# Reciprocals through scratch memory, and the edge stage taken tile by tile, in a four-layer graph kernel

**Profiler page.** How to read it: one execution, slowest core, us unless ns; L and a number is a source line. 1 busy time by engine, 2 the same in 40 slices (tenths; PEclk the granted TensorE clock), 3 DMA queues, 4 the chain that set the end, 5 groups by cost and what they waited for, 6 DMA issues and landing times. The chain is left out here.

```text
span 417.6 us, 7535 instructions; the slowest of 8 cores (415.0 to 417.6 us)
## 1 busy us (share of the span) xinstructions
PE 369.9 (89%) x2921; PEld 236.1 (57%) x2921; DVE 280.8 (67%) x445; ACT 230.6 (55%) x443; POOL 191.2 (46%) x128
## 2 busy tenths in 40 slices
PE   4778999999999999999997988877999979995880
PEld 4436676766667666676665744762434435553550
DVE  2488888988889897898984149643148941147854
ACT  2267877787777877678686528932103020027743
POOL 1265655646556464564751037306924678006200
PEclk9999999999999999999999999996999998999797
DMA  6930000000000000000000000009000000000001
GB/s 143 321 57 10 2 2 0 2 2 2 2 2 2 2 2 2 0 2 2 2 2 1 2 2 0 2 2 151 0 2 0 0 2 0 2 2 2 0 2 25
DMA packets 15141, 7.84 MB, mean 19 GB/s; under 512 B 12994, under 2 KB 14082, under 8 KB 15106
## 3 DMA queue, kind: packets, MB, share of 16 engines
q1 hardware_dynamic: 15106, 7.35, 7.7%
HBM read 7.09 MB, written 0.26 MB: 18 GB/s over the span
## 5 line engine op out<-in xcount | busy, mean ns | idle before, releaser
L771 POOL TENSOR_SCALAR st_floor_l<-st_tiles 128x1024 bf16<-128x1024 f32 x36 | 130.7, 3631 | 108.9 <-DVE st_tiles L534 108.9
L666 ACT ACTIVATE st_tiles<-st_tiles,st_neg_max 128x1024 f32<-128x1024 f32 x72 | 82.6, 1149 | 50.0 <-DVE st_neg_max L547 50.0
L534 DVE TENSOR_TENSOR st_tiles<-st_S,graph 128x1024 f32<-128x1024 f32 x72 | 85.3, 1219 | 29.2 <-PE st_S L378 29.1
L388 PEld LDWEIGHTS st_turn<-ident,st_tiles 128*128 128x128 f32 x576 | 61.5, 141 | 37.1 <-ACT st_tiles L666 35.4
L388 PE MATMUL st_turn<-ident,st_tiles 128*128 128x128 f32 x576 | 73.7, 279 | 8.1 <-ACT st_tiles L666 6.0
L673 ACT ACTIVATE turned<-st_turn 128x512 f32<-128x512 f32 x144 | 74.3, 601 | 8.9 <-PE st_turn L388 8.9
L378 PE MATMUL st_S<-st_keys,st_queries 64*128 64x512 f32 x256 | 65.3, 629 | 4.0 <-DVE st_tiles L534 4.0
L420 PEld LDWEIGHTS st_mix<-turned,x_cur 128*64 128x64 f32 x1024 | 55.9, 137 | 13.4 <-ACT turned L673 7.3
L420 PE MATMUL st_mix<-turned,x_cur 128*64 128x128 f32 x1024 | 62.6, 275 | 0.0
L547 DVE CUSTOM_DVE_ANT_0 st_tiles<-st_tiles,st_floor_e 128x1024 f32<-128x1024 f32 x36 | 43.9, 1220 | 0.1
L547 DVE CUSTOM_DVE_ANT_0 st_tiles<-st_tiles,st_floor_l 128x1024 f32<-128x1024 f32 x36 | 43.8, 1217 | 0.0
(11 more groups left out here) (206 smaller groups left out, 427.8 us busy)
## 6 DMA issues: line engine op xcount, KB each, us to landing
graph<-in_adj SPq DMA_DIRECT2D x8, 512.0 KB, 11.3
la_w<-in_L_gnn_weight SPq DMA_DIRECT2D x4, 256.0 KB, 5.8
head_w<-in_L_gnn_Wh SPq DMA_DIRECT2D x2, 256.0 KB, 6.2
turned<-in_L_gnn_weight SPq DMA_DIRECT2D x2, 256.0 KB, 6.3
x_cur<-in_x SPq DMA_DIRECT2D x2, 128.0 KB, 5.1
st_out_w<-in_L_gnn_W_out SPq DMA_DIRECT2D x1, 256.0 KB, 13.7
out<-x_cur SPq DMA_DIRECT2D x2, 64.0 KB, 1.7
out<-x_cur SPq DMA_DIRECT2D x4, 32.0 KB, 1.5
```

The lines of the kernel that those rows point to most:

```text
L388: last = pe.transpose(bank[:, at(0, j, P)], tiles[:, t % RING, at(0, g * TPH + j, P)], k["ident"][:, :])
L534: dve.tensor_tensor(tiles[:, t % RING, :], S[:, side, :], k["graph"][:, i, :], ALU.mult).then_inc(taken[side], 1)
L666: act.activation(tiles[:, t % RING, :], tiles[:, t % RING, :], ACT.Exp, bias=neg_max[:, u % 4, i:i + 1], scale=-1.0, accum_out=row_sum[:, ...
L771: pool.tensor_scalar(floor_l[:, p % 2, :], tiles[:, late(p) % RING, :], 0.0, NEG_HEADS, ALU.is_equal, ALU.mult).then_inc(floor_l_in, 1)
```

**Old kernel.**

| what | before |
|---|---|
| time, median of 3 (lowest to highest) | 419.26 us (419.12 to 419.42) |
| time of the profiled execution | 419.37 us |
| span in the trace (slowest core, core 4) | 417.6 us |
| spans of all cores | 415.0 to 417.6 us |
| TensorE busy (share of the span) | 369.9 us (89%) |
| VectorE busy | 280.8 us (67%) |
| ScalarE busy | 230.6 us (55%) |
| GpSimd busy | 191.2 us (46%) |

**Reference program.**

```python
x = _layernorm(x + _L0_gnn_ref(x, adj, ...))   # 8-head attention, then one attention head over the heads' outputs
x = _layernorm(x + _L1_gnn_ref(x, adj, ...))   # Chebyshev orders 0, 1, 2 with per-node weights
x = _layernorm(x + _L2_gnn_ref(x, adj, ..., 0))# three rounds of message passing
x = _layernorm(x + _L3_gnn_ref(x, adj, ...))   # edge attention

def gat_layer(x, graph, W, b):                 # L0, for each head and for the output
    h = x @ W
    s = jnp.einsum('bnd,bmd->bnm', h, h) * graph
    s = jnp.where(s == 0.0, NEG_INF, s)
    a = jax.nn.softmax(s, axis=2)
    return jnp.einsum('bnm,bmd->bnd', a, h) + b

# L2: three rounds
    effects = jnp.einsum('nm,bmd->bnd', adj_matrix, v)
    h = jnp.concatenate([v, effects], axis=-1)
    h = jax.nn.relu(jnp.einsum('bnk,dk->bnd', h, W1) + b1)
    v = jnp.einsum('bnk,dk->bnd', h, W2) + b2

# L3
    h = jnp.matmul(input, W)
    e = jax.nn.leaky_relu(s_src[:, :, None] + s_dst[:, None, :], negative_slope=ALPHA)   # s = h . a, halves of a
    attention = jax.nn.softmax(jnp.where(mask[None, :, :], e, NEG_INF), axis=2)
    return jax.nn.elu(jnp.matmul(attention, h))
```

**Patch.** The spread of the softmax reciprocals of heads 0 to 6 goes through scratch memory in the chip's main memory: one store of the transposed reciprocals and two loads that repeat them over 64 partitions each. The last head keeps the matmuls. In the orders one gather stands ahead of a scale. In the first passing round both hidden halves come before the news. In the last round the residual and the weights are centred ahead of time, and the norm runs in two halves. In the edge stage the values' matmuls use 64 rows, mixing goes tile by tile in groups of 2, 2, 2, 1 and 1 tiles, the mix copies stand one tile later in ScalarE's list, ScalarE computes the first two shifts and takes part of the last copies, and the final norm's statistics of the last four tiles are taken together. The rest of the diff declares tiles and semaphores.

```diff
@@ -313,6 +315,14 @@
             sync.wait_ge(late_in, 16 * LATE_LOADS)
+            for u in range(HEADS - 1):
+                wait_taken(sync, "inverse", u, 0)
+                sync.dma_start(row_scratch[u], inv_rows[:, u % 2, :]).then_inc(rows_stored, 16)
+                sync.wait_ge(rows_stored, 16 * (u + 1))
+                wait_count(sync, mixed_in, u)
+                for half in range(2):
+                    sync.dma_start(scale[at(0, half, C), :].rearrange("p (t n) -> p t n", t=TPH),
+                                   row_scratch[u, half * TPH:(half + 1) * TPH, :].unsqueeze(0).broadcast_to([C, TPH, P])).then_inc(scale_in, 16)
@@ -441,14 +451,17 @@
             def turn_inverse(u):
-                pe.wait_ge(inv_split, 2 * u + 2)
                 bank, full = bank_for("inverse", u, 0)
+                if u < HEADS - 1:
+                    pe.wait_ge(inv_in, u + 1)
+                    pe.transpose(bank[0:NT, 0:P], row_inv[:, u % 4, :], k["ident"][:, :]).then_inc(full, 1)
+                    return
+                pe.wait_ge(inv_split, 2)
                 pe.transpose(bank[0:2 * NT, 0:P], inv_parts.rearrange("p a t -> p (a t)").bitcast(F32), k["ident"][:, :]).then_inc(full, 1)
...
-                if u == 0:
-                    pe.wait_ge(pick_in, 2)
+                pe.wait_ge(pick_in, 2)
                 wait_taken(pe, "inverse", u, 0)
@@ -574,7 +587,10 @@
                         wait_filled(dve, "back", u - 1, half)
-                wait_taken(dve, "spread", u, 0)
+                if u < HEADS - 1:
+                    dve.wait_ge(scale_in, 32 * (u + 1))
+                else:
+                    wait_taken(dve, "spread", u, 0)
                 dve.tensor_tensor(mixed[:, :], mix[:, :], scale[:, :], ALU.mult).then_inc(mixed_in, 1)
@@ -694,8 +710,10 @@
                 bank, free = wait_filled(act, "inverse", u, 0)
-                if u:
-                    wait_filled(act, "spread", u - 1, 0)
+                if u < HEADS - 1:
+                    wait_count(act, rows_stored, 16 * (u - 1))
+                    act.activation(inv_rows[:, u % 2, :], bank[0:NT, 0:P], ACT.Copy).then_inc(free, 1)
+                    return
                 act.activation(inv_t[:, :], bank[0:2 * NT, 0:P], ACT.Copy).then_inc(free, 1)
@@ -785,10 +801,12 @@
-    WARM_PASSING, WARM_EDGES = 6, 4
-    EDGE_PIECES = [(0, NT // 2), (NT // 2, NT - 2), (NT - 2, NT)]
-    NORMS = [(0, NT)] + ORDER_PIECES + [(0, NT)] + EDGE_PIECES
-    AFTER_ATTENTION, AFTER_ORDERS, AFTER_PASSING, AFTER_EDGES = 0, 1, 4, 5
+    WARM_ATTENTION, WARM_PASSING, WARM_EDGES = 2, 3, 4
+    GROUPS = [(0, 2), (2, 4), (4, 6), (6, 7), (7, 8)]
+    EDGE_PIECES = [(0, 4), (4, 6), (6, 8)]
+    NORMS = [(0, NT)] + ORDER_PIECES + [(0, TPH), (TPH, NT)] + EDGE_PIECES
+    LAST = (4, NT)
+    AFTER_ATTENTION, AFTER_ORDERS, AFTER_PASSING, AFTER_EDGES = 0, 1, 4, 6
@@ -1057,16 +1091,31 @@
+            def turn_x4():
+                for p in range(2):
+                    bank, full = take_bank("x4", p)
+                    if p == 0:
+                        keep_warm(bank, WARM_PASSING)
+                    pe.wait_ge(normed, AFTER_PASSING + 1 + p)
+                    for t in range(2):
+                        last = pe.transpose(bank[:, at(0, t, P)], x_cur[:, 4 * p + 2 * t:4 * p + 2 * t + 2, :].rearrange("p a c -> p (a c)"),
+                                            k["ident"][:, :])
+                    last.then_inc(full, 1)
+
             def edge_values():
-                taken(pe, "x4")
-                pe.wait_ge(edge_w_in, 2)
+                pe.wait_ge(edge_w_in, 1)
                 places = [take_bank("dst", half) for half in range(2)]
-                for half, (bank, full) in enumerate(places):
-                    pe.matmul(bank, dst_w[:, half, :], x_pairs[:, :], start=True, stop=True).then_inc(full, 1)
+                for p in range(2):
+                    taken(pe, "x4", p)
+                    own = at(0, p, QUARTER)
+                    for half, (bank, full) in enumerate(places):
+                        last = pe.matmul(bank[:, own], dst_w[rows(half), :], x_pairs[rows(half), own], start=True, stop=True)
+                        if p == 1:
+                            last.then_inc(full, 1)
                 places = [take_bank("nat", half) for half in range(2)]
...
                     for half, (bank, full) in enumerate(places):
-                        last = pe.matmul(bank[:, at(0, t, C + 1)], x_pairs[:, at(0, t, P)], values_w[:, half, :],
+                        last = pe.matmul(bank[:, at(0, t, C + 1)], x_pairs[rows(half), at(0, t, P)], values_w[rows(half), :],
                                          start=True, stop=True)
@@ -1081,25 +1130,30 @@
-            def mixing(Q):
-                for i in (2 * Q, 2 * Q + 1):
-                    for g in range(2):
-                        taken(pe, "tile", i, g)
-                if Q == 0:
+            def mixing(i):
+                Q = edge_group(i)
+                first, end = GROUPS[Q]
+                for g in range(2):
+                    taken(pe, "tile", i, g)
+                if i == 0:
                     for half in range(2):
                         taken(pe, "nat", half)
-                bank, full = take_bank("mix", Q)
+                if i == first:
+                    mix_banks[Q] = take_bank("mix", Q)
+                bank, full = mix_banks[Q]
                 for t in range(NT):
-                    last = pe.matmul(bank[rows(t % 2), 0:QUARTER], nat[:, slot(t), :], quarter_row(Q, t // TPH)[:, t % TPH, :],
-                                     start=t < 2, stop=t >= NT - 2)
-                last.then_inc(full, 1)
+                    last = pe.matmul(bank[rows(t % 2), at(0, i - first, P)], nat[:, slot(t), :],
+                                     quarter_row(i // 2, t // TPH)[:, t % TPH, at(0, i % 2, P)], start=t < 2, stop=t >= NT - 2)
+                if i == end - 1:
+                    last.then_inc(full, 1)
...
                 bank, full = take_bank("back", Q)
-                for t in range(2):
-                    last = pe.matmul(bank[:, at(0, t, C)], mixed[:, Q % 2, at(0, t, P)], k["dups"][:, 0:C], start=True, stop=True)
+                first, end = GROUPS[Q]
+                for i in range(first, end):
+                    last = pe.matmul(bank[:, at(0, i - first, C)], mixed[:, i % 4, :], k["dups"][:, 0:C], start=True, stop=True)
                 last.then_inc(full, 1)
@@ -1144,9 +1199,9 @@
             hiddens(0)
+            hiddens(1)
             taken(pe, "later")
             news(0, 0)
-            hiddens(1)
             for r in range(1, STEPS):
@@ -1159,19 +1214,28 @@
                 effects(r, 1, mid_slots)
+                if r == STEPS - 1:
+                    pe.wait_ge(residual_in, 2)
                 news(r, 0)
...
-            turn_pairs(("x4",), x_cur, normed, AFTER_PASSING + 1, WARM_PASSING)
+            turn_x4()
             edge_values()
-            for j in range(NT + 2):
-                if j < NT:
-                    turn_tile(j)
-                if 2 <= j <= NT and j % 2 == 0:
-                    mixing(j // 2 - 1)
-                if 3 <= j and j % 2 == 1:
-                    back(j // 2 - 1)
+            for j in range(NT - 2):
+                turn_tile(j)
+                if j:
+                    mixing(j - 1)
+                if j >= 4:
+                    back(j - 4)
+            mixing(5)
+            turn_tile(6)
+            turn_tile(7)
+            back(2)
+            mixing(6)
+            mixing(7)
+            back(3)
+            back(4)
@@ -1251,6 +1316,22 @@
                 dve.wait_ge(x_sum, n + 1)
+
+            def take_hidden(r, q):
+                bank, free = filled(dve, "hidden", r, q, 1)
+                dve.tensor_scalar(stack[rows(1), 1, at(0, q, QUARTER)], bank[rows(1), 0:QUARTER],
+                                  (later_b if r else b1c)[rows(1), 0:1], 0.0, ALU.add, ALU.max).then_inc(free, 1)
+
+            def centre_residual():
+
+                dve.wait_ge(x_biased, 1)
+                dve.tensor_reduce(residual_sum[:, :], x_cur[:, :, :], AX.X, ALU.add).then_inc(residual_summed, 1)
+                dve.tensor_reduce(new_w_sum[:, :], new_w[:, :, :], AX.X, ALU.add).then_inc(residual_summed, 1)
+                dve.wait_ge(residual_summed, 2)
+                dve.scalar_tensor_tensor(out=x_cur[:, :, :], in0=rows_of(residual_sum[:, :]), scalar=-1.0 / C, in1=x_cur[:, :, :],
+                                         op0=ALU.mult, op1=ALU.add).then_inc(residual_in, 1)
+                dve.scalar_tensor_tensor(out=new_w[:, :, :], in0=rows_of(new_w_sum[:, :]), scalar=-1.0 / C, in1=new_w[:, :, :],
+                                         op0=ALU.mult, op1=ALU.add).then_inc(residual_in, 1)
@@ -1282,31 +1363,48 @@
                 bank, free = filled(dve, "tile", i, g)
-                if i % 2 == 0 and Q >= 2:
+                if i % 2 == 0 and i >= 4:
                     filled(dve, "mix", Q - 2)
...
```

(279 more changed lines are left out.)

44 lines of the change are left out of this document (26 added, 18 removed).

**After the run.** Change in run time: -4.9%.

The changed kernel takes 398.5 us (median, 398.1 to 400.0) against 419.3 us of before: ratio of the means 0.9512, 95% interval 0.948 to 0.9543, that is 20.5 us less (4.88% of 419.3). One run of the kernel before at 451.9 us, and one at 437.5 us in the last experiment but one, are left out of the ratios as disturbed.

What follows compares the result with a forecast made beforehand. The prediction took TensorE to bound the attention and eight raises and exponents to bound the edge stage. Savings of 4 + 1.4 + 7.5 + 5.5 = 18.4 us gave 401 us, range 395 to 408.

Steps and rivals of the forecast that it cites:

- Attention, 4 us forecast: Attention, to 260 us: store and broadcast loads replace seven heads' picking matmuls (4.6 us) on bounding TensorE, saving 4 us.
- The feared other side: Attention: scratch loads land late, 3 us for each of seven heads, TensorE waits; costs 21 us, time 426 us; slower 0.03.
- A gather ahead of a scale and the first round's order: Orders and first passing round: gather before a scale, second hidden half before its news; an estimated 1.4 us saved.
- From the last news on single operations wait on one another: Last news to first exponent: serial whole-tile operations shortened, first maximum near 371 us, first exponent near 374.5.
- a lead of 7.5 us: Edge stage: raises and exponents of about 2.4 us each bound it; last exponent from 400.05 to about 392.5 us.
- The end behind the last exponent: Last exponent's start to final scale: tile-by-tile mixing, shared copies and one shared norm cut 15 us to about 9.5, saving 5.5.
- The clock in the edge stage, with fewer warming matmuls, may take some back: Edge stage: TensorE's granted clock, with fewer warming matmuls, may take back some of the gain; no size given.

Runs made afterwards that it cites:

- the last experiment but one: The kernel after with the shifts of the first two tiles on GpSimd again and the second raise ahead of the first exponent: 400.7 us, ratio 0.9568.

**Why the prediction held, and where its terms were off.**

Forecast were 401.0 us (395 to 408) and a gain of 18.4 us; measured were 398.5 us, a gain of 20.5 us, with 19.9 us on the mean span of the eight cores.

The main cause, the largest of five parts, is the order of work in the edge stage: with the old order put back from the stage's second exponent on, and all else of the change left in, the kernel took 405.8 us and the mean span rose by 6.9 us. With the reciprocals through scratch memory alone the kernel before fell to 415.5 us (span 4.1 less); with the warming matmuls and the first round's order alone to 416.3 us (3.0 less); with the last norm in one piece again the kernel after rose by 2.5 us, with the first two shifts on GpSimd again by 1.8 us. That makes 18.3 us, and with the 1.8 us that stayed between last hidden state and first maximum 20.1 of 19.9. The agreement is partly chance: two of the parts were added to the kernel before and three taken from the kernel after, and each of these runs had its own granted clock in the edge stage.

- *Attention, 4 us forecast from 4.6 us of matmuls on the engine that bounds it.* It came: the 28 matmuls of seven heads went, and the attention ended 3.9 us sooner. The reason given was read too broadly: not every slice of TensorE's busy time before 260 us reads nine tenths; 17 of the 25 do, from 42 to 219 us. The feared other side, loads that land late, did not come: a load lands 2.9 us after its issue, and at least 3.6 us before it is needed.
- *A gather ahead of a scale and the first round's order, 1.4 us forecast.* This step was mis-sized, and no row stood behind its figure. The stretch with the gather went from 44.01 to 44.03 us on the mean, so it brought next to nothing: 0.2 us on seven cores, while the eighth took 45.51 us, as the granted clock fell to 0.50 there from 291.0 us on. The first round brought 1.9 us, 0.7 by the order itself and 1.2 since TensorE's clock stayed up: on the six cores where it had fallen, 16 products took 1.95 us, where a core at the lower clock took 3.44. And two warming matmuls ahead of the product after the attention, which the sum did not have at all, brought 1.4 us: 3.65 instead of 5.50 us for 16 matmuls on the cores compared, at a granted clock of 1.00 instead of 0.66, so at 2.4 GHz throughout instead of partly at 1.2. The Trainium skill, "TensorE: Matmul & The Clock Gate", Part 1, says that the throttled state is the default and that activity releases it; the two rows agree.
- *From the last news on single operations wait on one another; first maximum near 371 us, first exponent near 374.5, last near 392.5, a lead of 7.5 us.* The chain was right: the stretch to the first maximum shrank by 4.84 us (375.81 less that is 371.0), and the first exponent moved by 7.4 us in all. The lead at the last exponent was 9.2 us, not 7.5: eight raises and exponents with their copies were put at 18 us and took 16.6. The pace of 2.4 us for a raise and an exponent was that of the kernel before, whose 18.9 us held 4.0 us of waits in front of two mix copies (copies of the mixed product out of PSUM); without such a wait the pair takes 2.17 us. In the new order ScalarE waits at most 0.8 us in front of these two copies, with the old order in the same kernel 3.52 us on the slowest core. Of the first exponent's 2.6 us only 1.8 reach the end (1.4 on the cores with the fastest exponents), because with the shifts on GpSimd a raise (1.2 us) is done ahead of the first exponent that must otherwise follow it.
- *The end behind the last exponent, 5.5 us forecast.* This step was put too high. Measured are 4.1 us from last exponent to last scale, and the store of four tiles at once gives back 0.6 us (2.96 instead of 2.34 us). The single joint norm still stands as a chain behind the last exponent: 11.1 us, forecast 9.5.
- *The clock in the edge stage, with fewer warming matmuls, may take some back.* On the whole it did not: from first to last exponent the mean granted clock over the cores was 0.84 before and 0.94 after. Nothing separates why it rose. What it is worth shows within the kernel after: with a granted clock of 1.00 from 366 to 376 us the kernel after needs 15.9 us from first to last exponent (three cores), with 0.83 there 16.9 to 17.1 us (five cores).

The errors of the terms had both signs, 2.0 and 1.7 us too little and 2.0 us too much, and partly cancelled. That the sum came within 1.5 us of the mean span is in part luck.

**What to carry to other kernels.**

Where an engine works a list in order, look at what stands in front of each wait: ScalarE stood 2.56 us at a copy whose data was not ready, with the next raise and exponent behind it. Moving that copy alone by one place was worth 0.45 to 0.65 us at equal clock; the whole old order cost 2.65 us there, and what the rest of it is made of was not separated. In a serial tail take off what does not depend on the last result (a mean taken from the weights and the residual beforehand), and halve the rest so that one half's statistics run under the other's arithmetic: together that was worth 2.2 us on the core whose clock did not change. Cost a pause of TensorE with the slower matmuls after it, not only with the pause: the first 16 matmuls after one took 5.50 us instead of 3.65.

**What the runs showed of the hardware.**

A GpSimd operation on a single column took 2.20 us while VectorE ran its maxima back to back, 1.25 us for the next, under the last maximum, and 0.29 us once they were over; three such operations held ScalarE's first exponent for 1.75 us. The Trainium skill, "GPSIMD Engine Reference", section 1 (Specifications), says that GpSimd shares its SBUF interfaces with VectorE and contends with VectorE instructions that have two SBUF inputs; the maximum reads two, the mask and the scores, and the durations agree. They agree on the input count too: in the changed kernel such an operation took 0.30 us while VectorE copied from PSUM, which is one input, and 1.15 us under the next maximum.

```profile
367.75 1.29 DVE L1368 COPY turned<-la_psum 128x512 f32<-128x512 f32 x2
368.79 0.30 POOL L1743 TENSOR_SCALAR la_neg_leak<-la_neg_dst,la_src 128x1 f32<-128x1 f32 x1
368.96 1.21 DVE L1360 CUSTOM_DVE_ANT_0 turned<-la_mask,turned 128x1024 f32<-128x1024 bf16 x1
369.18 1.15 POOL L1745 TENSOR_SCALAR la_neg_max<-la_neg_edge,la_neg_leak 128x1 f32<-128x1 f32 x1
```

In one execution of one program three cores kept a granted clock of 1.00 in the same ten microseconds in which five fell to 0.83, and it was worth about 1.06 us at the end of the eight exponents: ScalarE waited 0.81 us for the second mixed product on those five, and not at all on the three. Differences below a microsecond in this stage therefore need all eight cores, or cores of the same granted clock.

A busy TensorE did not always keep its clock. On core 4 of the changed kernel it was busy for 7.0 of the 7.0 us from 284 to 291 us at a granted clock of 1.00, at last with products of 16 rows and transposes, and from 291.0 to 294.4 us, busy throughout, it had 0.50. That core lost 1.7 us of the orders by it (45.51 us against 43.82 on the seven others).
